# Weighted one-hots of a graph kernel's scatter, made by VectorE alone

## The chip, the cores and the metric

The kernel runs on one core of a Trainium2 chip. Times are device microseconds of one execution; the time of a kernel is the median of its runs. The engines are TensorE (PE in the profile; PEld is its weight load), VectorE (DVE), ScalarE (ACT), GpSimd (POOL) and SyncE (SP), which run side by side and wait for one another through semaphores.

## What is computed

Four graph layers over 3125 nodes of 256 features and 53125 edges, each followed by a residual and a layer norm. The third is an attention over edges, and the change lies in it:

```python
x_norm = _layernorm(x, ln_g, ln_b)
q, k, v = x_norm @ Wq.T + bq, x_norm @ Wk.T + bk, x_norm @ Wv.T + bv
dk = silu(edge_attr @ Wdk.T + bdk)
dv = silu(edge_attr @ Wdv.T + bdv)
attn = silu(sum(q[dst] * k[src] * dk, axis=1)) * cosine_cutoff(edge_weight)
msg = v[src] * dv * attn[:, None]
agg = segment_sum(msg, dst, num_segments=N)
out = agg @ Wo.T + bo
```

## The kernel before

`attention_edges` walks the edges, sorted by destination, in 440 steps of 128 edges (an edge in each partition), and takes G = 4 steps as a group: 110 groups. A Fori of two turns with 50 groups each and a tail of ten groups run on every engine. All edges of a step go to nodes of one tile of 128, so a step's sum per node is one matmul: the transposed one-hot matrix `hot` (edge by node, each row holding the edge's attention weight in its node's column) times the messages.

For group m each engine does, in the order of the code:

- **SyncE** loads the edge attributes (`attr`, a ring of five groups) and the destinations as a row for all partitions (`dst_all`).
- **GpSimd** issues, at L2084, one indirect DMA a step, which gathers k and v of the source nodes into `kv`, a ring of five groups. It waits for the message of five groups earlier (`messaged`), and every fifth group copies the next indices first.
- **TensorE** (`make`, then `scatter`) multiplies the attributes by the weights in three passes a step (L2100 to L2102) into `ps_d`, picks q of the destination with the one-hot `pick` (L2115) into `ps_q`; then, for the group before, clears a row with a small zero matmul (L2128) and multiplies `hot` with `message` (L2134) into `ps_m`. The scatter waits for `messaged` and, step by step, for `hots`.
- **ScalarE** (`turn`): `gate` turns the four scores into `attn` (L2168), `copy_later` copies part of the last group's sums from `ps_m` (L2187), `mark` makes `hot` from `spot_hot` times the weight (L2178, four activations), and `activate` makes `d_kv` = silu of `ps_d` for the next group (L2162, four activations).
- **VectorE** (`turn`): `pair` multiplies q by k (L2238, two), `score_steps` multiplies by dk and sums (L2246, four), `add` adds the last group's sums (L2267), `mark_spots` compares each edge's place with the node numbers, in f16, for the next group's four steps at once (L2225), `weigh` multiplies `attn` by the cutoff (L2252), `pick_places` makes `pick` two groups ahead (L2218), and `messages` multiplies v by dv (L2259).

Each engine runs its list in order, and nothing reorders it: a wait holds back everything behind it on its engine. Two chains tie VectorE and ScalarE together within a group: scores wait for the activations, the gate waits for the scores, the weights for the gate. `place` holds, per edge, the node's number within its tile, in f16; `node_of` holds the numbers 0 to 127 twice each in f16, side by side.

Of the kernel before, what the change touches and what calls it, by code (L numbers as in the profile page):

```python
# [8 lines left out]
F16 = mybir.dt.float16  # L9
BF16 = mybir.dt.bfloat16  # L10
I32 = mybir.dt.int32
ALU = mybir.AluOpType
ACT = mybir.ActivationFunctionType
# [1899 lines left out]
def attention_edges(nc, io, keep):  # L1913
# [10 lines left out]
    with Scope(nc, "edges") as outer:  # L1924

        place = outer.sb("place", [P, EDGE_STEPS], F16)
# [10 lines left out]
        with Scope(nc, "split") as sc:  # L1937
# [5 lines left out]
            def _(sp):  # L1943
# [3 lines left out]
                sp.dma_start(place[:, :], io["edge_places"]).then_inc(loaded, 16)  # L1947
# [21 lines left out]
        with Scope(nc, "edge") as sc:  # L1969
# [7 lines left out]
            spot_hot = sc.sb("spot_hot", [P, 2, G // 2, P, 2], F16)  # L1977
# [10 lines left out]
            (set_up, sources, spot_hots, hots, multiplied, q_picked, picks, activated, paired, scored, gated,  # L1988
             weighted, messaged, scattered, added, copied, stored, tick) = (sc.sem(n) for n in (
                 "set_up", "sources", "spot_hots", "hots", "multiplied", "q_picked", "picks", "activated", "paired",  # L1990
# [164 lines left out]
            def _(act):  # L2155
# [15 lines left out]
                def mark(g, m):  # L2171
                    act.wait_ge(weighted, g + m + 1)
                    act.sem_inc(tick, 1)
                    act.wait_ge(spot_hots, g + m + 1)
                    act.sem_inc(tick, 1)
                    for k in range(G):
                        slot = m % 2 * G + k
                        nc.scalar.activation(hot[:, slot, :], spot_hot[:, m % 2, k // 2, :, k % 2], ACT.Identity,  # L2178
                                             scale=weight[:, slot:slot + 1]).then_inc(hots, 1)

# [9 lines left out]
                def turn(g, m, value, more=True):  # L2190
                    gate(g, m)
                    copy_later(g, m - 1, value)
                    mark(g, m)
# [7 lines left out]
                mark(0, 0)  # L2201
# [11 lines left out]
            def _(dve):  # L2213
# [7 lines left out]
                def mark_spots(g, m):  # L2221

                    dve.wait_ge(hots, g * G + m * G + G)
                    pairs = [P, G // 2, P, 2]
                    nc.vector.tensor_tensor(  # L2225
                        spot_hot[:, m % 2, :, :, :], keep["node_of"][:, :, :].unsqueeze(1).broadcast_to(pairs),
                        place[:, bass.ds(g * G + m * G, G)].rearrange("p (m t) -> p m t", t=2).unsqueeze(
                            2).broadcast_to(pairs), ALU.is_equal).then_inc(spot_hots, 1)
# [41 lines left out]
                def turn(i, m, value, picks_on=True, more=True):  # L2270
# [5 lines left out]
                    if more:  # L2276
                        mark_spots(g, m + 1)
                    weigh(g, m)
                    if picks_on:
                        pick_places(g, m + 2)  # L2280
# [249 lines left out]
```

## Time and profile before

| | us |
|---|---|
| median of 3 runs | 2159.95 (2156.05 to 2160.06) |
| the profiled execution | 2158.09 |
| its span, first to last instruction | 2156.4 |
| busy: PE, DVE, ACT, POOL | 1743.3, 1320.8, 836.3, 594.6 |
| edge loop, first to last message (L2259) | 1210.8 to 1852.1 |

The busy times are those of the whole span, in which several stages with different limits follow one another; the edge loop is less than a third of it. What a change in the loop does is therefore read from the loop's own rows: a view of the timeline gives, for one engine, the start of an instruction, its duration, and in brackets the idle time before it. Instructions of one engine overlap a little, so the time that one takes in a row of them is the distance from start to start, less than its duration by some 0.08 us on VectorE.

### The profile page before, as it was taken

How to read it: one execution, taken by the hardware profiler on the slowest of the kernel's cores; microseconds unless marked ns; L12 is line 12 of the kernel's file. 1: busy time of each engine (PE TensorE's matmuls, PEld its weight loads, DVE VectorE, ACT ScalarE, POOL GpSimd, SP SyncE). 2: the span in 40 equal slices, each digit the busy share in tenths (PEclk: the TensorE clock that was granted, in tenths of full speed). 3: DMA queues.
4: the chain of work that ended last, by engine and by line, in shares of the span. 5: the costliest groups of instructions: out<-in, count | busy, mean ns of one | idle time of the engine just before them, and what ended most of it. 6: DMA issues, size and time to landing. Idle time of an engine off the chain costs nothing. (4 is left out here: it accounts for less than half of the span.)

```text
span 2156.4 us, 41861 instructions
## 1 busy us (share of the span) xinstructions
PE 1743.3 (81%) x9195; PEld 1049.5 (49%) x9196; DVE 1320.8 (61%) x3207; ACT 836.3 (39%) x1592; POOL 594.6 (28%) x578
## 2 busy tenths in 40 slices
PE   4666666599999889599667699997999999548974
PEld 2444444245655534355344365554566666334543
DVE  8777776434355311247667698887799998362016
ACT  2055565100012111123201587776688888311000
POOL 1000000011001000000020677777677777110001
PEclk8566666799999999899879899999999999789997
DMA  2000000883344543533133678777788877666524
GB/s 91 4 1 0 0 0 0 274 291 98 126 119 119 155 137 100 163 92 91 49 112 116 196 227 228 227 220 219 201 226 229 224 227 221 195 216 207 165 70 143
DMA packets 261478, 311.59 MB, mean 144 GB/s; under 512 B 82618, under 2 KB 222444, under 8 KB 261310
## 3 DMA queue, kind: packets, MB, share of 16 engines
q1 hardware_dynamic: 217421, 157.83, 25.2%
q0 software_dynamic: 43904, 151.94, 23.1%
q8 instruction: 69, 1.13, 0.2%
q14 instruction: 84, 0.68, 0.1%
HBM read 245.14 MB, written 64.54 MB: 144 GB/s over the span
## 5 line engine op out<-in xcount | busy, mean ns | idle before, releaser
L2084 POOL DMA_INDIRECT edge_kv<-kv,edge_src_now x440 | 494.2, 1123 | 151.9 <-issue 127.2
L2162 ACT ACTIVATE edge_d_kv<-edge_ps_d,third_d_scale 128x512 f32<-128x512 f32 x440 | 264.5, 681 | 9.9 <-PE edge_ps_d L2102 9.8
L1268 PE MATMUL layers_sums<-first_adj 128*128 128x512 f16 (+2 forms) x1200 | 231.5, 354 | 0.0
L2134 PE MATMUL edge_ps_m<-edge_message,edge_hot 128*128 128x256 f32 x880 | 220.6, 394 | 6.9
L641 ACT ACTIVATE first_adj<-build_part 128x1200 f32 x136 | 159.1, 1170 | 117.9 <-PE build_part L674 98.7
L2246 DVE SCALAR_TENSOR_TENSOR edge_prod<-edge_prod,edge_d_kv 128x256 f32<-128x256 f32 x440 | 180.8, 426 | 30.4
L2100 PE MATMUL edge_ps_d<-third_w_high,edge_attr 128*128 128x512 f16 x440 | 168.9, 384 | 18.7 <-issue 11.2
L1268 PEld LDWEIGHTS layers_sums<-first_adj 128*128 128x128 f16 x1200 | 117.4, 98 | 114.8 <-issue 8.0
L2134 PEld LDWEIGHTS edge_ps_m<-edge_message,edge_hot 128*128 128x128 f32 x880 | 154.0, 191 | 39.1 <-issue 0.4
L2238 DVE TENSOR_TENSOR edge_prod<-edge_ps_q,edge_kv 128x512 f32<-128x512 f32 x220 | 141.1, 682 | 50.2 <-DMA edge_kv<-kv,edge_src_now 24.9
L2101 PE MATMUL edge_ps_d<-third_w_low,edge_attr 128*128 128x512 f16 x440 | 168.3, 383 | 0.0
L2102 PE MATMUL edge_ps_d<-third_bias_parts,third_bias_row 128*128 128x512 f16 x440 | 168.3, 382 | 0.0
L917 PE MATMUL agg_sums<-second_adj,agg_parts 128*128 x800 | 137.8, 335 | 25.0 <-DVE agg_parts L840 25.0
L1268 PE MATMUL layers_sums<-first_adj,layers_held 128*128 128x512 f16 (+2 forms) x700 | 138.4, 360 | 23.0 <-DVE layers_held L1335 23.0
L674 PE MATMUL build_part<-build_col_hot,build_row_hot 128*128 128x200 f16 x816 | 146.6, 336 | 0.0
L2178 ACT ACTIVATE edge_hot<-edge_spot_hot,edge_weight 128x128 f32<-128x128 f16 x440 | 139.2, 390 | 0.4 <-DVE edge_weight L2252 0.4
L2259 DVE TENSOR_TENSOR edge_message<-edge_kv,edge_d_kv 128x1024 f32<-128x1024 f32 x110 | 133.7, 1216 | 0.0
L917 PEld LDWEIGHTS agg_sums<-second_adj,agg_parts 128*128 128x128 f16 x800 | 78.3, 98 | 84.5 <-issue 29.0
L668 PE MATMUL build_part<-build_zero 128*128 128x200 f16 x136 | 42.7, 314 | 93.6 <-ACT first_adj L641 86.3
L2115 PE MATMUL edge_ps_q<-edges_q_parts,edge_pick 128*128 x880 | 114.1, 273 | 0.0
L1268 PEld LDWEIGHTS layers_sums<-first_adj,layers_held 128*128 128x128 f16 x700 | 68.9, 99 | 90.9 <-issue 26.0
L2187 ACT ACTIVATE third_total<-edge_ps_m 128x768 f32 x110 | 89.2, 811 | 53.0 <-DVE third_total L2267 52.7
(340 smaller groups left out, 2489.3 us busy)
## 6 DMA issues: line engine op xcount, KB each, us to landing
adj_copy<-first_adj SPq DMA_DIRECT2D x5, 3200.0 KB
second_adj<-adj_copy SPq DMA_DIRECT2D x6, 2500.0 KB, 9.9
edge_dst_all<-dst_place SPq DMA_DIRECT2D x110, 128.0 KB
edge_attr<-attr_parts SPq DMA_DIRECT2D x440, 32.0 KB
first_tables<-attr_t POOLq DMA_DIRECT2D x32, 416.0 KB, 4.0
first_tables<-attr_t SPq DMA_DIRECT2D x64, 208.0 KB, 2.7
attr_parts<-first_tables SPq DMA_DIRECT2D x128, 104.0 KB, 2.5
edge_kv<-kv,edge_src_now POOLq DMA_INDIRECT x440
```

The source lines that it names most:

```text
L641: nc.scalar.activation(later.rearrange("p s (j w) -> p j s w", w=BUILD_W), part[:, m % 2, 2 * SLOT_COLS:].rearrange("p (j c) -> p j c", c= ...
L674: last = nc.tensor.matmul(part[:, g % 2, bass.ds(at[k], BUILD_COLS)], row_hot[:, slot, k // 2, :, k % 2], col_hot[:, slot, k // 2, :, k % ...
L917: last = nc.tensor.matmul(ps[:, par, h, 0:CHUNK], parts[:, s, part, h * P:(h + 1) * P], adj[:, s, bass.ds((j * 2 + par) * CHUNK, CHUNK)], ...
L1268: last = nc.tensor.matmul(sums[:, g % 2, h, 0:width(c)], parts(p, s)[:, part * D + h * P:part * D + (h + 1) * P], matrix(p, c, s), start=( ...
L2084: nc.gpsimd.indirect_dma_start(kv[:, step, :], None, io["kv"], bass.IndirectOffsetOnAxis(ap=src_now[:, turn, step:step + 1], axis=0), boun ...
L2100: nc.tensor.matmul(ps_d[:, k, :], attr[:, slot * G + k, :], w_high[:, :], start=True, stop=False)
L2101: nc.tensor.matmul(ps_d[:, k, :], attr[:, slot * G + k, :], w_low[:, :], start=False, stop=False)
L2102: nc.tensor.matmul(ps_d[:, k, :], bias_row[:, :], bias_parts[:, :], start=False, stop=True).then_inc(multiplied, 1)
L2134: last = nc.tensor.matmul(to, hot[:, m % 2 * G + k, :], message[:, m % 2 * G + k, :], start=(k == 0), stop=True, skip_group_check=True)
L2162: nc.scalar.activation(d_kv[:, m % 2 * G + k, :], ps_d[:, k, :], ACT.Silu, scale=d_scale[:, 0:1]).then_inc(activated, 1)
L2238: nc.vector.tensor_tensor(prod[:, two:two + 2, :], ps_q[:, b, :, :], kv[:, slot * G + 2 * b:slot * G + 2 * b + 2, 0:D], ALU.mult).then_inc ...
L2246: nc.vector.scalar_tensor_tensor(prod[:, slot, :], prod[:, slot, :], 1.0, d_kv[:, slot, 0:D], ALU.mult, ALU.mult, accum_out=score[:, slot: ...
```

## The change

ScalarE's four weighting activations and VectorE's f16 one-hot of four steps go, and with them `spot_hot` and its semaphore. In their place VectorE makes each step's `hot` in one tensor_scalar, (node number == place) times weight, with two column scalars, `place` and `weight`. [...] The four stand right behind `weigh` and wait for it, and stand ahead of `pick_places` and `messages`; `mark_spots` had stood ahead of `weigh`, one group earlier.

```diff
+        place_f16 = outer.sb("place_f16", [P, EDGE_STEPS], F16)
+        place = outer.sb("place", [P, EDGE_STEPS])
...
-                def mark(g, m):
-                    act.wait_ge(weighted, g + m + 1)
-                    act.sem_inc(tick, 1)
-                    act.wait_ge(spot_hots, g + m + 1)
-                    act.sem_inc(tick, 1)
-                    for k in range(G):
-                        slot = m % 2 * G + k
-                        nc.scalar.activation(hot[:, slot, :], spot_hot[:, m % 2, k // 2, :, k % 2], ACT.Identity,
-                                             scale=weight[:, slot:slot + 1]).then_inc(hots, 1)
...
-                def mark_spots(g, m):
-
-                    dve.wait_ge(hots, g * G + m * G + G)
-                    pairs = [P, G // 2, P, 2]
-                    nc.vector.tensor_tensor(
-                        spot_hot[:, m % 2, :, :, :], keep["node_of"][:, :, :].unsqueeze(1).broadcast_to(pairs),
-                        place[:, bass.ds(g * G + m * G, G)].rearrange("p (m t) -> p m t", t=2).unsqueeze(
-                            2).broadcast_to(pairs), ALU.is_equal).then_inc(spot_hots, 1)
+                def mark(g, m):
+
+                    dve.wait_ge(weighted, g + m + 1)
+                    for k in range(G):
+                        slot = m % 2 * G + k
+                        nc.vector.tensor_scalar(hot[:, slot, :], keep["node_of"][:, :, 0],
+                                                place[:, bass.ds(g * G + m * G + k, 1)], weight[:, slot:slot + 1],
+                                                ALU.is_equal, ALU.mult).then_inc(hots, 1)
...
                     if value is not None:
                         add(g, m - 1, value)
-                    if more:
-                        mark_spots(g, m + 1)
                     weigh(g, m)
+                    mark(g, m)
                     if picks_on:
                         pick_places(g, m + 2)
                     messages(g, m)
...
-                mark_spots(0, 0)
+                nc.vector.tensor_copy(place[:, :], place_f16[:, :]).then_inc(placed, 1)
+                dve.wait_ge(placed, 1)
```

How the instructions stand on VectorE, in a turn of the loop's body, from the add to the message, before (ISA and REGISTER_ALU are register and wait instructions):

```order
L2267 SCALAR_TENSOR_TENSOR third_total<-third_total,edges_same,edge_ps_m 128x256
L2225 ISA
L2225 TENSOR_TENSOR edge_spot_hot<-all_node_of,edges_place 128x512
L2252 ISA
L2252 TENSOR_TENSOR edge_weight<-edge_attn,edges_cut 128x4
L2217 REGISTER_ALU
L2218 TENSOR_SCALAR edge_pick<-edge_dst_all,all_partition 128x512
L2259 TENSOR_TENSOR edge_message<-edge_kv,edge_d_kv 128x1024
```

and the same place after the change, whose line numbers are lower by 8 to 12:

```order
L2255 SCALAR_TENSOR_TENSOR third_total<-third_total,edges_same,edge_ps_m 128x256
L2240 ISA
L2240 TENSOR_TENSOR edge_weight<-edge_attn,edges_cut 128x4
L2214 REGISTER_ALU
L2214 TENSOR_SCALAR edge_hot<-all_node_of,edges_place,edge_weight 128x128
L2214 ISA
L2214 TENSOR_SCALAR edge_hot<-all_node_of,edges_place,edge_weight 128x128
L2214 ISA
L2214 TENSOR_SCALAR edge_hot<-all_node_of,edges_place,edge_weight 128x128
L2214 ISA
L2214 TENSOR_SCALAR edge_hot<-all_node_of,edges_place,edge_weight 128x128
L2205 REGISTER_ALU
```

One instruction between add and weights has gone, and four, each with a register instruction, stand between weights and pick.

On ScalarE, from the gate to the first activation of the next group, before:

```order
L2168 ACTIVATE edge_attn<-edge_score,all_q_scale 128x4
L2187 REGISTER_ALU
L2187 ISA
L2187 ACTIVATE third_total<-edge_ps_m 128x768
L2178 ACTIVATE edge_hot<-edge_spot_hot,edge_weight 128x128 x4
L2158 REGISTER_ALU
L2160 REGISTER_ALU
L2162 ACTIVATE edge_d_kv<-edge_ps_d,third_d_scale 128x512
```

and after:

```order
L2168 ACTIVATE edge_attn<-edge_score,all_q_scale 128x4
L2177 REGISTER_ALU
L2177 ISA
L2177 ACTIVATE third_total<-edge_ps_m 128x768
L2158 REGISTER_ALU
L2160 REGISTER_ALU
L2162 ACTIVATE edge_d_kv<-edge_ps_d,third_d_scale 128x512
```

The four activations between copy and activations have gone; the rest keeps its place.

## Rows read from the trace of the kernel before

**Rows 1.** One line's instructions (L2259), up to 1501 and from 1520 us.

```profile
L2259 DVE TENSOR_TENSOR edge_message<-edge_kv,edge_d_kv x51: 1204/1217/1230, 1210.8 to 1500.5; 128x1024 f32<-128x1024 f32 x51
...
L2259 DVE TENSOR_TENSOR edge_message<-edge_kv,edge_d_kv x59: 1204/1216/1243, 1523.6 to 1852.1; 128x1024 f32<-128x1024 f32 x59
```

**Rows 2.** Timeline of DVE, one group: start us, duration us, instruction.

```profile
1704.98 1.22 DVE L2259 TENSOR_TENSOR edge_message<-edge_kv,edge_d_kv 128x1024 f32<-128x1024 f32 x1
1706.12 1.28 DVE L2238 TENSOR_TENSOR edge_prod<-edge_ps_q,edge_kv 128x512 f32<-128x512 f32 x2
...
1709.07 0.42 DVE L2246 SCALAR_TENSOR_TENSOR edge_prod<-edge_prod,edge_d_kv 128x256 f32<-128x256 f32 x1
...
1709.53 0.48 DVE L2267 SCALAR_TENSOR_TENSOR third_total<-third_total,edges_same,edge_ps_m 128x256 f32 x1
1709.93 0.42 DVE L2225 TENSOR_TENSOR edge_spot_hot<-all_node_of,edges_place 128x512 f16<-128x512 f16 x1
1710.27 0.19 DVE L2252 TENSOR_TENSOR edge_weight<-edge_attn,edges_cut 128x4 f32<-128x4 f32 x1
1710.38 0.34 DVE L2218 TENSOR_SCALAR edge_pick<-edge_dst_all,all_partition 128x512 f16<-128x512 f16 x1
1710.64 1.21 DVE L2259 TENSOR_TENSOR edge_message<-edge_kv,edge_d_kv 128x1024 f32<-128x1024 f32 x1
```

**Rows 3.** Timeline of DVE, last group.

```profile
1848.88 1.29 DVE L2238 TENSOR_TENSOR edge_prod<-edge_ps_q,edge_kv 128x512 f32<-128x512 f32 x2 [1.24 <-DMA edge_kv<-kv,edge_src_now]
1850.08 0.42 DVE L2246 SCALAR_TENSOR_TENSOR edge_prod<-edge_prod,edge_d_kv 128x256 f32<-128x256 f32 x1
...
1851.12 0.42 DVE L2246 SCALAR_TENSOR_TENSOR edge_prod<-edge_prod,edge_d_kv 128x256 f32<-128x256 f32 x1
...
1852.00 0.16 DVE L2252 TENSOR_TENSOR edge_weight<-edge_attn,edges_cut 128x4 f32<-128x4 f32 x1
```

**Rows 4.** Timeline of ACT, the group of rows 2.

```profile
1704.76 0.81 ACT L2187 ACTIVATE third_total<-edge_ps_m 128x768 f32 x1 [0.38 <-DVE third_total L2267]
1705.46 1.27 ACT L2178 ACTIVATE edge_hot<-edge_spot_hot,edge_weight 128x128 f32<-128x128 f16 x4
1706.63 2.40 ACT L2162 ACTIVATE edge_d_kv<-edge_ps_d,third_d_scale 128x512 f32<-128x512 f32 x4
1709.62 0.30 ACT L2168 ACTIVATE edge_attn<-edge_score,all_q_scale 128x4 f32<-128x4 f32 x1 [0.59 <-DVE edge_prod L2246]
```

**Rows 5.** Timeline of PE, then its group by line: count | busy us, mean ns | idle.

```profile
1706.35 0.17 PE L2128 MATMUL edge_ps_m<-edge_zero 128*128 128x8 f16 x1
...
1712.00 0.17 PE L2128 MATMUL edge_ps_m<-edge_zero 128*128 128x8 f16 x1
...
L2128 PE MATMUL edge_ps_m<-edge_zero 128*128 128x8 f16 x110 | 18.3, 167 | 21.1 <-DVE edge_message L2259 20.5
```

**Rows 6.** Groups by line, from 1199 us to the loop's end: POOL.

```profile
L2084 POOL DMA_INDIRECT edge_kv<-kv,edge_src_now x436 | 489.9, 1124 | 149.9 <-issue 125.3 <-POOL edge_src_now L2078 18.4 <-DVE edge_message L2259 6.2
```

**Rows 7.** Timeline of DVE: other stages' tensor_scalars with two column scalars.

```profile
13.41 1.29 DVE L267 TENSOR_SCALAR prep_away_e<-prep_step_no,prep_ends 104x440 f16<-104x440 f16 x4
...
16.79 1.69 DVE L267 TENSOR_SCALAR prep_away_b<-prep_step_no,prep_ends 104x816 f16<-104x816 f16 x4
...
1926.91 1.71 DVE L1001 TENSOR_SCALAR attn_result<-attn_y,attn_mean_var,attn_inverse 128x256 f32 x5 [1.42 <-POOL attn_inverse L1010]
```

**Rows 8.** Timeline of ACT and of DVE, a weigh that waited for its gate.

```profile
1715.58 0.30 ACT L2168 ACTIVATE edge_attn<-edge_score,all_q_scale 128x4 f32<-128x4 f32 x1 [0.87 <-DVE edge_prod L2246]
...
1716.00 0.16 DVE L2252 TENSOR_TENSOR edge_weight<-edge_attn,edges_cut 128x4 f32<-128x4 f32 x1
```

**Rows 9.** Timeline of DVE: operations that wait for the one before.

```profile
1177.29 0.15 DVE L536 TENSOR_SCALAR qkv_bits<-qkv_top 128x1 int32<-128x1 int32 x1
1177.48 0.15 DVE L538 TENSOR_SCALAR qkv_exponent<-qkv_bits 128x1 int32<-128x1 int32 x1
```

**Rows 10.** Timeline of POOL and of DVE, a pick during a gather's issue.

```profile
1642.13 1.01 POOL L2084 DMA_INDIRECT edge_kv<-kv,edge_src_now  x1 [0.30 <-issue]
...
1642.66 0.57 DVE L2218 TENSOR_SCALAR edge_pick<-edge_dst_all,all_partition 128x512 f16<-128x512 f16 x1
```

More of the change, by code:

```diff
@@ L1924, in attention_edges @@
     with Scope(nc, "edges") as outer:
-        place = outer.sb("place", [P, EDGE_STEPS], F16)
+        place_f16 = outer.sb("place_f16", [P, EDGE_STEPS], F16)
+        place = outer.sb("place", [P, EDGE_STEPS])
         cut = outer.sb("cut", [P, EDGE_STEPS])
@@ L1946, in _ @@
                 sp.dma_start(packed[:, :], io["edge_groups"].rearrange("(o s) -> o s", o=1)).then_inc(loaded, 16)
-                sp.dma_start(place[:, :], io["edge_places"]).then_inc(loaded, 16)
+                sp.dma_start(place_f16[:, :], io["edge_places"]).then_inc(loaded, 16)
                 sp.dma_start(cut[:, :], io["edge_cuts"]).then_inc(loaded, 16)
@@ L1976, in attention_edges @@
             d_kv = sc.sb("d_kv", [P, U, 2 * D])
-            spot_hot = sc.sb("spot_hot", [P, 2, G // 2, P, 2], F16)
             hot = sc.sb("hot", [P, U, P])
@@ L1987, in attention_edges @@
             gathered, attr_in, dst_in = sc.sems("gathered", RING), sc.sems("attr_in", RING), sc.sems("dst_in", 2)
-            (set_up, sources, spot_hots, hots, multiplied, q_picked, picks, activated, paired, scored, gated,
+            (set_up, sources, placed, hots, multiplied, q_picked, picks, activated, paired, scored, gated,
              weighted, messaged, scattered, added, copied, stored, tick) = (sc.sem(n) for n in (
-                 "set_up", "sources", "spot_hots", "hots", "multiplied", "q_picked", "picks", "activated", "paired",
+                 "set_up", "sources", "placed", "hots", "multiplied", "q_picked", "picks", "activated", "paired",
                  "scored", "gated", "weighted", "messaged", "scattered", "added", "copied", "stored", "tick"))
@@ L2192, in turn @@
                     copy_later(g, m - 1, value)
-                    mark(g, m)
                     if more:
@@ L2200, in _ @@
                 gate(0, 0)
-                mark(0, 0)
                 activate(0, 1, range(G))
@@ L2268, in add, with turn @@
                                                    ALU.add).then_inc(added, 1)
-                def turn(i, m, value, picks_on=True, more=True):
+                def turn(i, m, value, picks_on=True):
                     g = i * BODY
@@ L2297, in _ @@
                 for m in range(TAIL - 1):
-                    turn(LOOPS - 1, m + 1, values[m], picks_on=m + 3 < TAIL, more=m + 2 < TAIL)
+                    turn(LOOPS - 1, m + 1, values[m], picks_on=m + 3 < TAIL)
                 add(LAST, TAIL - 1, values[TAIL - 1])
```

## The prediction

> **What bounds the kernel now.** I first looked for the stage. The span is 2156.4 us, and the edge loop with its 110 groups of four steps fills about 641 us of it: the message multiplications, one per group, start from 1210.8 to 1500.5 (51 of them, so 50 periods of 5.79 us), then comes a gap of 23.1 us at the loop's back edge, then 59 more from 1523.6 to 1852.1 (58 periods of 5.66 us) [rows 1]. The change touches nothing outside this loop but one cast.
>
> Next the timeline of VectorE in one group [rows 2]. From one message (1704.98) to the next (1710.64) are 5.66 us: the pair products 1.14 us after it, the fourth score 2.95 us after these, the add, the place one-hots, the weights, the picks, the message. The four scores should be read against an unhindered group: in the last one, pairs to first score take 1.20 us and a score 0.347 us ((1851.12 - 1850.08) / 3) [rows 3], together 2.24 us up to the fourth score's start, against 2.95 us in rows 2. VectorE thus waits 0.7 us a group there, and for ScalarE: its four activations run 1706.63 to 1709.03 and the fourth score starts at 1709.07 [rows 2, 4].
>
> ScalarE's own ring closes through that wait: gate 0.30, copy (0.70 to the next start), weighted one-hots (1.17), activations (2.40), fourth score, gate again 0.55 us after it [rows 2, 4]. So ScalarE's one-hots, 1.17 us per group, do stand on the path. This is what the change takes away. But two others are nearly as late. TensorE repeats in 5.65 us (1706.35 to 1712.00), and within that idles 0.19 us on average (21.1 us over 110) before its zero matmul, nearly all for the message [rows 5]; its floor is thus near 5.45 us. GpSimd, which issues the gathers of k and v, spends 489.9 us busy and 149.9 us idle on 436 issues, of which 125.3 are its own issue time and only 6.2 a wait for messages [rows 6]; with 7 us for copying indices that is 5.94 us per group of four. It is slower than VectorE. VectorE lives on the lead of five groups that the ring of buffers allows, and which GpSimd wins back in the 23 us gap. In the last group VectorE idled 1.24 us for such a gather [rows 3].
>
> **Part by part.** *ScalarE loses four activations a group*: its ring falls from about 5.55 to 4.4 us and binds no more. The scores then start unhindered, 0.7 us earlier. *VectorE loses the place one-hots*, 0.34 us from start to start (1709.93 to 1710.27), *and gains four tensor_scalars of 128 columns with two column scalars*. No such shape is in the trace. The nearest rows are tensor_scalars with two column scalars: 440 f16 columns take (1.29 - 0.38) / 3 = 0.303 us from start to start, 816 take (1.69 - 0.49) / 3 = 0.401 us, so 0.26 ns a column above a fixed 0.189 us; 256 f32 columns take (1.71 - 0.41) / 4 = 0.325 us, 0.53 ns a column above the same fixed part [rows 7]. The new one reads every second f16 and writes f32, so I take the f32 rate: 0.189 + 128 x 0.00053 = 0.257 us, 1.03 us for four. Upper bound: a step of two costs it the double rate, 1.07 ns a column: 0.325 us each, 1.30 us for four. Lower bound: the f16 rate, 0.222 us each, 0.89 us.
>
> Here the Trainium skill speaks for the change: "VectorE: DVE Perf Modes", section "The TRN2 errata — SBUF-src ops pay a fixed extra latency per instruction", prices an SBUF operation at 58 cycles plus columns over the rate. By it the four would be some 0.51 us, an estimate, and the sum would fall to a group of 5.4 us, below today's. Rows 7, with 0.325 us for 256 columns where the same formula gives 0.19, speak against it; I go by the rows.
>
> *The wait for the gate comes into the open.* Now, add and place one-hots cover it. The gate begins 0.55 us after the fourth score's start (1709.07 to 1709.62) and lasts 0.30 [rows 2, 4]. The add ends its slot about 0.35 + 0.40 = 0.75 us after that start, so it covers all but 0.1 us. From the gate's end to the weights: 0.12 us within the loop (1715.88 to 1716.00), where the wait compares with a register [rows 8]; in the last group the same stretch is shorter, 1851.12 to 1852.00 from fourth score to weights, 0.88 us against 0.97 [rows 3]. Behind the waiting weights stand, on VectorE, all the one-hots, the picks and the message, and TensorE's scatter waits for the last.
>
> *A new wait on itself*: the first one-hot waits until the weights are written. In a chain of one-column operations that wait for each other, 0.15 us long, the next starts 0.19 us after the one before [rows 9]. With the register instruction that the order shows ahead of it (some 0.09 us, the difference of 0.12 and the 0.03 us of the last group) I take 0.28 us from weights to one-hot; bounds 0.19 and 0.30.
>
> VectorE's group, from message to message: 1.14 + 1.20 + 1.04 (three scores) + 0.85 (to the gate's end) + 0.12 + 0.28 + 1.03 + 0.26 (pick to message) = **5.92 us**, with no slack in it. Before, the same path without waits was 1.14 + 1.20 + 1.39 + 0.40 + 0.34 + 0.11 + 0.26 = 4.84 us: the change adds 1.1 us to an engine that had 0.8 us of slack.
>
> *Meeting GpSimd.* A pick normally takes 0.35 us; the one at 1642.66 took 0.57, begun 0.53 us into a gather issue (1642.13, itself undisturbed at 1.01) [rows 10]. So this kind of operation is held up to 0.22 us when it begins in the latter half of an issue. Today that meets one short operation a group; afterwards 1.3 us of them, nearly as long as the 1.48 us between two issues (645.6 us over 435), so about one hold a group of 0 to 0.22 us. I take 0.1. The group is then **6.02 us** in the loop, and 5.84 us in the last ten groups, whose waits are with constants (0.09 us less twice).
>
> *What hides nowhere, what hides.* The cast of the places (440 columns, under 1 us with its wait) lies where VectorE waits for the first q products: nothing. If that cover were gone it would cost 1 us once. TensorE at 5.45 to 5.65 us and ScalarE at 4.4 follow. GpSimd at 5.94 is a hair faster than VectorE, so it stays at the ring's end and seldom makes it wait; its 23 us gap stays.
>
> **The sum**, against the profiled execution of 2158.1 us (span 2156.4; the median of the runs is 2159.95, the profiled one lies between their ends): first loop 50 x 6.02 - 289.7 = +11.3; second 48 x 6.02 + 10 x 5.84 - 328.5 = +18.9; first group's one-hots ahead of the first message, less the last scatter's wait on ScalarE, +0.8. Together +31, of which I leave 1 to waits for GpSimd's gathers that the longer group swallows. The forecast is 2158.1 + 30 = **2188 us**.
>
> **Rivals.** (A) *Short side of the terms*: no holds, self-wait 0.19, the gate half covered: 5.8 us a group. The gathers' 5.9 then decide the first loop (+2 us), the second costs 48 x 5.82 + 57.5 - 328.5 = +8: 2169 us. For it: GpSimd is the slower engine now. Chance 0.14. (B) *The step of two halves the rate*: +0.27 us x 108 = +29 on the forecast, 2217 us. For it: no row has a step of two. Chance 0.14. (C) *The one-hots starve the gather issue*: each gather issue waits out the whole run of one-hots, 1.03 us a group. GpSimd then needs about 6.9 us a group, 109 x 6.9 = 752 against 645.6 us: 2264 us. Against it: the issue at 1642.13 lasted 1.01 us with the pick inside it [rows 10]. The Trainium skill states this mechanism in "SBUF — State Buffer", section "Who interferes with whom": an operation in a 2-port mode locks GpSimd out for its whole length; by that rule the gathers would be the bound. The row shows VectorE held instead, so a low chance: 0.06. (D) *Not slower*: a one-hot costs about half of what I take, 0.13 us. VectorE's group is then 5.4 us, ScalarE no longer binds, and the gather issue decides everywhere, at the pace at which it ends today (last gather at 1844 us). 2156 us, no gain to be had. It decides from a one-hot below 0.18 us. Chance 0.05. (The change doing something else than it says is covered by none: the order shows four one-hots a group on VectorE and none on ScalarE.)
>
> **Numbers.** Forecast 0.61 (2178 to 2198), A 0.14, B 0.14, C 0.06, D 0.05. A range from 2168 to 2222 holds the forecast, B and most of A. A measurement of this kernel tells about 0.2% from no change, 4.3 us: slower by more 0.93, within 0.04, faster 0.03.
>
> **What would show it.** In the profile after: one-hots on VectorE 0.26 us apart (0.32 for B, 0.13 for D), 0.34 us long each; weights some 0.97 us after the fourth score; scores 0.35 us apart with activations done well before; messages 6.0 us apart in both loops, evenly; more picks or one-hots at 0.4 to 0.6 us than today's few; ScalarE idle before its gate; gather issues still near 1.12 us on average, GpSimd waiting for messages far longer than 6 us (under C they grow towards 1.4). Wrong would be a gap between messages that stays at 5.6, or VectorE idle for gathers in most groups.

## The result and the profile after

| | before | after |
|---|---|---|
| median of the runs, us | 2160.01 (2156.05 to 2160.49) | 2195.61 (2190.66 to 2200.04) |
| profiled execution, us | 2158.09 | 2195.05 |
| its span | 2156.4 | 2193.4 |
| first loop, 50 message periods | 289.7 | 308.7 |
| gap at the back edge | 23.1 | 25.9 |
| second loop and tail, 58 periods | 328.5 | 346.5 |

After takes 1.0168 of before, 95% interval [1.0143, 1.0193]: slower by 35.6 us. The edge loop holds all of it. Its first message starts 1.1 us earlier and what follows its last one is 1.6 us shorter, so 19.0 + 2.8 + 18.0 - 1.1 - 1.6 = 37.1 us, the spans' difference of 37.0.

The message's instructions, up to 1530 and from 1530 us (before: [rows 1]):

```profile
L2247 DVE TENSOR_TENSOR edge_message<-edge_kv,edge_d_kv x51: 1204/1212/1224, 1209.7 to 1518.4; 128x1024 f32<-128x1024 f32 x51
...
L2247 DVE TENSOR_TENSOR edge_message<-edge_kv,edge_d_kv x59: 1205/1212/1223, 1544.2 to 1890.7; 128x1024 f32<-128x1024 f32 x59
```

Read it as starts: 308.7 / 50 = 6.17 us a group in the first loop, (1890.7 - 1544.2) / 58 = 5.97 in the rest. The two loops thus differ more than before (5.79 and 5.66).

Now VectorE's timeline in one group of the second loop (before: [rows 2]):

```profile
1701.19 1.22 DVE L2247 TENSOR_TENSOR edge_message<-edge_kv,edge_d_kv 128x1024 f32<-128x1024 f32 x1
1702.33 1.28 DVE L2226 TENSOR_TENSOR edge_prod<-edge_ps_q,edge_kv 128x512 f32<-128x512 f32 x2
1703.53 0.41 DVE L2234 SCALAR_TENSOR_TENSOR edge_prod<-edge_prod,edge_d_kv 128x256 f32<-128x256 f32 x1
...
1704.56 0.42 DVE L2234 SCALAR_TENSOR_TENSOR edge_prod<-edge_prod,edge_d_kv 128x256 f32<-128x256 f32 x1
...
1705.10 0.48 DVE L2255 SCALAR_TENSOR_TENSOR third_total<-third_total,edges_same,edge_ps_m 128x256 f32 x1
1705.54 0.16 DVE L2240 TENSOR_TENSOR edge_weight<-edge_attn,edges_cut 128x4 f32<-128x4 f32 x1
1705.84 1.12 DVE L2214 TENSOR_SCALAR edge_hot<-all_node_of,edges_place,edge_weight 128x128 f32<-128x128 f16 x4
1706.88 0.34 DVE L2206 TENSOR_SCALAR edge_pick<-edge_dst_all,all_partition 128x512 f16<-128x512 f16 x1
1707.14 1.22 DVE L2247 TENSOR_TENSOR edge_message<-edge_kv,edge_d_kv 128x1024 f32<-128x1024 f32 x1
```

From message to message: 1.14 to the pairs, 1.20 to the scores, 1.03 to the fourth, 0.98 to the weights, 0.30 to the first one-hot, 1.04 for the four (each (1.12 - 0.34) / 3 = 0.26 us from start to start), 0.26 for the pick: 5.95 us. There is no idle mark in these rows, yet two of the distances are longer than the work in them. Fourth score and add alone would take 0.35 + 0.39 = 0.74 of the 0.98, and the weights take some 0.14 where what follows does not need them (both measured further down, with the message first). These two uncovered waits, 0.24 and 0.16 us, are what an eye that looks only for brackets would miss. The first is set by the gate (below: 1705.12 + 0.30, then 0.12 to the weights), with another right behind it: the add starts 0.54 us after the score, not 0.35, and ends its slot at 1705.49.

ScalarE and GpSimd over the same time (before: [rows 4, 10]), two fences:

```profile
1700.64 2.42 ACT L2162 ACTIVATE edge_d_kv<-edge_ps_d,third_d_scale 128x512 f32<-128x512 f32 x4
1705.12 0.30 ACT L2168 ACTIVATE edge_attn<-edge_score,all_q_scale 128x4 f32<-128x4 f32 x1 [2.06 <-DVE edge_prod L2234]
```

```profile
1701.23 2.06 POOL L2084 DMA_INDIRECT edge_kv<-kv,edge_src_now  x1 [0.30 <-issue]
1703.60 1.23 POOL L2084 DMA_INDIRECT edge_kv<-kv,edge_src_now  x1 [0.30 <-issue]
1705.13 1.01 POOL L2084 DMA_INDIRECT edge_kv<-kv,edge_src_now  x1 [0.30 <-issue]
1706.45 1.01 POOL L2084 DMA_INDIRECT edge_kv<-kv,edge_src_now  x1 [0.30 <-issue]
1707.76 1.48 POOL L2084 DMA_INDIRECT edge_kv<-kv,edge_src_now  x1 [0.30 <-issue]
```

ScalarE now idles 2.06 us before its gate, where it had 0.59 in [rows 4]. GpSimd's issue at 1701.23 began 0.04 us after the message of 1701.19 and took 2.06 us instead of 1.01; the one at 1707.76, 0.62 us into a message, took 1.48; the one at 1706.45, which began inside the one-hots and reached into the message, took 1.01. So the message lengthens an issue that begins under it, and the new one-hots don't.

The groups by line, from 1199 us to the loop's end (count | busy us, mean ns | idle before, by releaser; before: [rows 5, 6]):

```profile
L2084 POOL DMA_INDIRECT edge_kv<-kv,edge_src_now x435 | 523.2, 1203 | 154.3 <-issue 125.5 <-POOL edge_src_now L2078 18.4 <-DVE edge_message L2247 10.3
...
L2226 DVE TENSOR_TENSOR edge_prod<-edge_ps_q,edge_kv 128x512 f32<-128x512 f32 x220 | 140.8, 680 | 31.1 <-PE edge_ps_q L2115 23.8 <-DMA edge_kv<-kv,edge_src_now 6.6 <-issue 0.7
...
L2214 DVE TENSOR_SCALAR edge_hot<-all_node_of,edges_place,edge_weight 128x128 f32<-128x128 f16 x440 | 124.2, 353 | 14.4 <-DVE edge_weight L2240 1.0
...
L2168 ACT ACTIVATE edge_attn<-edge_score,all_q_scale 128x4 f32<-128x4 f32 x110 | 32.7, 297 | 241.2 <-DVE edge_prod L2234 232.3 <-issue 8.8
...
L2128 PE MATMUL edge_ps_m<-edge_zero 128*128 128x8 f16 x110 | 18.3, 166 | 50.4 <-DVE edge_message L2247 50.3
```

An issue now takes 1203 ns on average, 1124 in [rows 6]; TensorE waits 50.3 us for messages, 20.5 in [rows 5]. One row of VectorE's timeline shows what the longer issues lead to, in the first loop:

```profile
1388.11 1.29 DVE L2226 TENSOR_TENSOR edge_prod<-edge_ps_q,edge_kv 128x512 f32<-128x512 f32 x2 [1.72 <-DMA edge_kv<-kv,edge_src_now]
```

The first gather that VectorE waits for comes at 1362 us, this one at 1388. Up to there the distances are mostly 5.94 to 5.96 us. The last 21 periods of the first loop take 133.2 us, 6.34 each: the lead has been used up, and GpSimd sets the pace. That the second loop escapes is a matter of how it starts. Counted from the rows, GpSimd is 3.5 groups ahead of VectorE when the first loop's second message starts, and 5.0, the whole ring, when the second loop's first does, since it catches up in the gap. VectorE begins to wait where some 2 are left, which the second loop reaches only near its end.

### The profile page after: what moved, and what is told of

Its sections match the earlier page's. It is cut to its first block and busy times, and to the rows that moved or that the text cites. A ratio compares the mean times of both kernels' runs of the same rounds, so it can differ in the third digit from the quotient of the medians.

```text
span 2193.4 us, 41832 instructions
## 1 busy us (share of the span) xinstructions
PE 1753.0 (80%) x9195; PEld 1052.3 (48%) x9196; DVE 1387.9 (63%) x3538; ACT 710.3 (32%) x1152; POOL 628.4 (29%) x578
## 3 DMA queue, kind: packets, MB, share of 16 engines
q1 hardware_dynamic: 217421, 157.83, 24.9%
q0 software_dynamic: 43904, 151.94, 23.1%
## 5 line engine op out<-in xcount | busy, mean ns | idle before, releaser
L2084 POOL DMA_INDIRECT edge_kv<-kv,edge_src_now x440 | 528.6, 1201 | 156.5 <-issue 127.8
L2100 PE MATMUL edge_ps_d<-third_w_high,edge_attr 128*128 128x512 f16 x440 | 169.1, 384 | 18.9 <-issue 12.8
L2234 DVE SCALAR_TENSOR_TENSOR edge_prod<-edge_prod,edge_d_kv 128x256 f32<-128x256 f32 x440 | 159.7, 417 | 0.0
L2214 DVE TENSOR_SCALAR edge_hot<-all_node_of,edges_place,edge_weight 128x128 f32<-128x128 f16 x440 | 124.2, 353 | 14.4 <-DVE edge_weight L2240 1.0
L917 PEld LDWEIGHTS agg_sums<-second_adj,agg_parts 128*128 128x128 f16 x800 | 78.7, 99 | 84.1 <-issue 28.6
L2168 ACT ACTIVATE edge_attn<-edge_score,all_q_scale 128x4 f32<-128x4 f32 x110 | 32.7, 297 | 241.2 <-DVE edge_prod L2234 232.3
```

Of the source, the lines that this page charges most:

```text
L917: last = nc.tensor.matmul(ps[:, par, h, 0:CHUNK], parts[:, s, part, h * P:(h + 1) * P], adj[:, s, bass.ds((j * 2 + par) * CHUNK, CHUNK)], ...
L2084: nc.gpsimd.indirect_dma_start(kv[:, step, :], None, io["kv"], bass.IndirectOffsetOnAxis(ap=src_now[:, turn, step:step + 1], axis=0), boun ...
L2100: nc.tensor.matmul(ps_d[:, k, :], attr[:, slot * G + k, :], w_high[:, :], start=True, stop=False)
L2234: nc.vector.scalar_tensor_tensor(prod[:, slot, :], prod[:, slot, :], 1.0, d_kv[:, slot, 0:D], ALU.mult, ALU.mult, accum_out=score[:, slot: ...
```

## The experiments

Theory: two uncovered waits in VectorE's group (scores to weights, weights to one-hots) make the loss, and a GpSimd that is slower than before keeps the first loop bound by gathers; ScalarE's relief brings little, since TensorE and GpSimd stand right behind it. Rivals, in turn: ScalarE had been the bound (its part alone then gains much); it is the one-hots' mere length on VectorE (no order of the same work then helps); the gather issues hold VectorE and set the second loop too. Message starts of all kernels, us (the position of the message within a group shifts the gap alone where it was moved, so the gap stands with the period behind it):

| | first loop, 50 | gap and next | 48 more (mean) | last 9 |
|---|---|---|---|---|
| before | 289.7 | 29.8 | 270.3 (5.63) | 51.5 |
| after | 308.7 | 33.3 | 286.6 (5.97) | 52.4 |
| ScalarE's part alone | 295.4 | 32.2 | 261.4 (5.45) | 51.7 |
| VectorE's part alone | 313.3 | 32.0 | 298.9 (6.23) | 53.9 |
| after, pick between | 305.4 | 31.6 | 285.9 (5.96) | 52.6 |
| after, message first | 291.0 | 28.6 | 265.2 (5.53) | 51.6 |
| before, plain loads | 281.3 | 31.3 | 270.4 (5.63) | 50.3 |
| after, plain loads | 298.5 | 32.7 | 285.9 (5.96) | 52.0 |
| pick between, plain loads | 290.2 | 33.0 | 278.0 (5.79) | 51.7 |
| message first, indices ahead | 278.9 | 29.4 | 265.4 (5.53) | 50.0 |
| before, indices ahead | 282.2 | 30.7 | 270.1 (5.63) | 50.3 |
| after, indices ahead | 299.8 | 33.4 | 286.5 (5.97) | 52.1 |
| before, message first | 317.6 | 28.4 | 301.7 (6.29) | 56.3 |
| the same, indices ahead | 316.8 | 29.2 | 301.9 (6.29) | 56.3 |

### ScalarE's part alone

On the changed kernel, nobody makes the one-hots:

```diff
                 def mark(g, m):
-                    dve.wait_ge(weighted, g + m + 1)
-                    for k in range(G):
...
+                    dve.sem_inc(hots, G)
...
+                nc.vector.memset(hot[:, :, :], 0.0).then_inc(placed, 1)
```

> The changed kernel with the four one-hots on VectorE left out: the one-hot tiles are filled with zeros once ahead of the loop, so every message is summed with weight zero, and ScalarE's half of the change stands alone. My theory: before the change GpSimd's gather issue (5.94 us a group) bound the loop as much as ScalarE's ring (5.6 us) did. With VectorE's path at 4.7 us and ScalarE's at 4.4 us the loop still takes 5.7 to 5.9 us a group: 2150 to 2162 us. Rival: ScalarE's ring alone bound the loop before; then TensorE's 5.45 us a group is next and the time falls to about 2130 us.

Measured: 2153.70 us against 2157.20, 0.9981 [0.9968, 0.9993]. Its messages, and VectorE's pair products:

```profile
L2242 DVE TENSOR_TENSOR edge_message<-edge_kv,edge_d_kv x51: 1204/1212/1221, 1210.5 to 1505.9; 128x1024 f32<-128x1024 f32 x51
...
L2242 DVE TENSOR_TENSOR edge_message<-edge_kv,edge_d_kv x59: 1205/1212/1226, 1531.6 to 1851.2; 128x1024 f32<-128x1024 f32 x59
```

```profile
L2221 DVE TENSOR_TENSOR edge_prod<-edge_ps_q,edge_kv 128x512 f32<-128x512 f32 x220 | 141.7, 686 | 96.4 <-DMA edge_kv<-kv,edge_src_now 52.1 <-PE edge_ps_q L2115 42.9 <-issue 0.9
```

Taking 1.17 us a group off ScalarE, and all one-hots off VectorE, is worth 3.5 us. The first loop is even longer (295.4 against 289.7), with 52.1 us of waits for gathers against 24.9 before. The second runs at TensorE's 5.45 us; TensorE is busy for all of 1600 to 1700 us. So the first loop (5.91 us a group) went as the theory had it, and the second as the rival. ScalarE was the latest of several, and no bound worth removing alone.

### VectorE's part alone

On the kernel before, VectorE makes the four new one-hots too, into a tile that nobody reads:

```diff
+                def idle_marks(g, m):
+                    dve.wait_ge(weighted, g + m + 1)
+                    for k in range(G):
+                        slot = m % 2 * G + k
+                        nc.vector.tensor_scalar(spare[:, slot, :], keep["node_of"][:, :, 0],
+                                                place_f32[:, bass.ds(g * G + m * G + k, 1)], weight[:, slot:slot + 1],
+                                                ALU.is_equal, ALU.mult).then_inc(spared, 1)
...
                     weigh(g, m)
+                    idle_marks(g, m)
```

> The kernel before, with ScalarE's one-hots kept, plus the four tensor_scalars of the change on VectorE at the same place, written to a tile that nobody reads. My theory (VectorE's serial path sets the loop): 1.14 + 1.20 + 1.39 + 0.40 + 0.34 + 0.29 + 1.03 + 0.26 = 6.05 us a group, so 2195 to 2205 us, as slow as the changed kernel or a little slower, since the place one-hots stay. Rival (the loss comes from something else that the change moves, such as the scatter's waits or ScalarE's order): near 2160 us.

Measured: 2212.94 us, 1.0258 [1.0240, 1.0277], +55.7 us. The direction was expected, the size missed: a group takes 6.23 us in the second loop, not 6.05. The step that was missing is the add. It starts 0.47 us (median) after the fourth score here and in after, 0.40 before, and where the message comes first (below) always 0.35. Here add and old one-hot stand between score and weights, 0.47 + 0.39 + 0.34 = 1.20, and the weights come 1.23 us after the score (median): the gate is covered, the add's delay is not. It fits a wait for TensorE's scatter, whose eight matmuls start behind the message. With plain loads in place of gathers (below) the changed kernel has the same 0.47, and its adds start 0.31 us (median) after the scatter's last matmul ends by the profile, nearly always; with the message first that matmul has ended 1.09 us before the add, and the delay is gone. No run took the scatter away by itself. The 0.05 us of the kernel before, whose scatter ended 0.96 us ahead of the add, are not explained by it. The parts' effects (-3.5 and +55.7) don't sum to the whole change's +35.6: this kernel still carries VectorE's old one-hot, 0.34 us a group, which in part covers the gate.

### The pick between weights and one-hots

On the changed kernel, to put other work between the weights and what waits for them:

```diff
                     weigh(g, m)
-                    mark(g, m)
                     if picks_on:
                         pick_places(g, m + 2)
+                    mark(g, m)
                     messages(g, m)
```

> The changed kernel with the picks moved between the weights and the one-hots, so that 0.26 us of work stands in the 0.29 us in which the first one-hot waits for the weights. My theory: messages 5.77 us apart instead of 5.95 in the second loop, -10 us there, and in the first loop as much as GpSimd allows: 2178 to 2186 us. Rival (GpSimd's issue, slowed by the one-hots to 6.28 us a group, bounds both loops): no change, 2195 us.

Measured: 2192.45 us, 1.0158 [1.0140, 1.0175]: nearly nothing gained, and above the expected range. The picks of after and of this kernel (lowest/median/highest ns) say why:

```profile
L2206 DVE TENSOR_SCALAR edge_pick<-edge_dst_all,all_partition x57: 336/342/410, 1544.0 to 1879.2; 128x512 f16<-128x512 f16 x57
```

```profile
L2206 DVE TENSOR_SCALAR edge_pick<-edge_dst_all,all_partition x57: 341/555/583, 1541.3 to 1876.1; 128x512 f16<-128x512 f16 x57
```

The median pick now takes 555 ns. Timelines of POOL and of VectorE in one group of this kernel:

```profile
1702.95 1.01 POOL L2084 DMA_INDIRECT edge_kv<-kv,edge_src_now  x1 [0.30 <-issue]
...
1703.50 0.55 DVE L2206 TENSOR_SCALAR edge_pick<-edge_dst_all,all_partition 128x512 f16<-128x512 f16 x1
1703.97 1.10 DVE L2214 TENSOR_SCALAR edge_hot<-all_node_of,edges_place,edge_weight 128x128 f32<-128x128 f16 x4
```

The pick begins 0.55 us into an issue and is held 0.21 us, as in [rows 10], but here in most groups: the phase between the engines repeats. The order saved some 0.17 us and lost it again.

### Plain loads in place of the gathers

To take the issues' part out, GpSimd loads a group's rows with one plain DMA, in the kernel before, the changed one and the one with the pick between. The gather is left out of what these three compute.

```diff
-                        for k in range(G):
-                            step = first * G + k
-                            nc.gpsimd.indirect_dma_start(
-                                kv[:, step, :], None, io["kv"],
...
+                        nc.gpsimd.dma_start(
+                            kv[:, first * G:first * G + G, :],
+                            io["kv"][0:G * P, :].rearrange("(k p) f -> p k f", p=P)).then_inc(gathered[first], 16)
```

VectorE's wait for `gathered` counts one DMA a group instead of four.

> The kernel before with the gathers left out: GpSimd issues one plain copy of 512 fixed rows of k and v per group instead of four indirect DMAs, so the values are wrong and GpSimd has almost nothing to do. My theory: with GpSimd out of the way, ScalarE's ring of 5.55 to 5.6 us a group shows in both loops: first loop 280 us instead of 290, second 275 instead of 277: 2145 to 2150 us. Rival (GpSimd never bound): loops unchanged, 2157 us.

> The changed kernel with the same plain copies instead of gathers. My theory: VectorE's path of 5.92 to 5.95 us a group in both loops: first loop 297 us instead of 309, second 291 to 292 instead of 294: 2180 to 2184 us. No one-hot or pick longer than 0.36 us. If the first loop's excess over the second (6.17 against 6.00 us a group) were VectorE's own, it would stay: 2195 us.

> The order of weights, picks, one-hots, message (as in e3_pick_between), again with plain copies instead of gathers. My theory: the 0.18 us that this order saves in the wait for the weights was given back in e3_pick_between because the pick now began 0.53 us into a gather issue and was held 0.2 us; without gather issues the group takes 5.77 us, 0.15 to 0.18 less than in e6_after_plain: 2162 to 2167 us. Rival (the order saves nothing by itself): same as e6_after_plain.

Measured, against a before of 2158.63 us: 2150.74 (0.9961 [0.9942, 0.9980]), 2192.75 (1.0153 [1.0115, 1.0191]) and 2171.12 us (1.0060 [1.0037, 1.0082]). Messages of the last two, the changed kernel first:

```profile
L2244 DVE TENSOR_TENSOR edge_message<-edge_kv,edge_d_kv x59: 1214/1218/1225, 1541.0 to 1886.3; 128x1024 f32<-128x1024 f32 x59
```

```profile
L2244 DVE TENSOR_TENSOR edge_message<-edge_kv,edge_d_kv x59: 1215/1218/1224, 1532.8 to 1870.1; 128x1024 f32<-128x1024 f32 x59
```

and the picks of the last one:

```profile
L2203 DVE TENSOR_SCALAR edge_pick<-edge_dst_all,all_partition x57: 346/353/354, 1531.5 to 1857.8; 128x512 f16<-128x512 f16 x57
```

Three things follow. Without issues the changed kernel's second loop keeps its 5.96 us, and that of the kernel before its 5.63, so gathers and their holds make nothing of the loss there. The changed kernel's first loop falls from 308.7 to 298.5 us: those 10 us come from the gather issues. But the first loop of the kernel before becomes 8.4 us shorter too (289.7 to 281.3), so of the 19.0 us that the change costs in the first loop, 17.2 are there without a single gather: GpSimd lengthens the first loop of both kernels, and adds only 1.8 us to their difference. (As a whole the changed kernel gained less than the 11 to 16 us forecast, since its first message comes 7.6 us later, at 1217.3; why isn't known.) And the pick between is now worth 16.0 us from first to last message (669.0 against 653.0 in the profiled executions; 21.6 by the medians, of which the changed kernel's rests on two runs), 0.16 us a group in the second loop. That agrees with the hold: with the issues gone the median pick is 353 ns, and a group takes 5.79 us. Of the three times, the first is at the upper edge of its expected range, the second 9 and the third 4 us above theirs.

### The message first

On the changed kernel the message, which needs neither weights nor one-hots, goes ahead of all three:

```diff
+                    messages(g, m)
                     weigh(g, m)
-                    mark(g, m)
                     if picks_on:
                         pick_places(g, m + 2)
-                    messages(g, m)
+                    mark(g, m)
```

> The changed kernel with the message ahead of the weights (it doesn't need them), then weights, picks, one-hots, so that neither the gate nor the weights are waited for. My theory: VectorE's path is 1.20 + 1.04 + 0.75 + 1.14 + 0.11 + 0.26 + 1.03 = 5.53 us; GpSimd's 5.9 us then binds as before the change: 2155 to 2168 us. If GpSimd stays at its 6.28 us a group because four one-hots a group stretch its issues: about 2190 us.

Measured: 2151.68 us, 0.9965 [0.9951, 0.9980]: a little below the kernel before and below the range expected, and 43.9 us below the changed one with the same instructions. VectorE's timeline:

```profile
1699.97 1.22 DVE L2247 TENSOR_TENSOR edge_message<-edge_kv,edge_d_kv 128x1024 f32<-128x1024 f32 x1
1701.10 0.21 DVE L2240 TENSOR_TENSOR edge_weight<-edge_attn,edges_cut 128x4 f32<-128x4 f32 x1
1701.24 0.34 DVE L2206 TENSOR_SCALAR edge_pick<-edge_dst_all,all_partition 128x512 f16<-128x512 f16 x1
1701.50 1.10 DVE L2214 TENSOR_SCALAR edge_hot<-all_node_of,edges_place,edge_weight 128x128 f32<-128x128 f16 x4
...
1705.10 0.47 DVE L2255 SCALAR_TENSOR_TENSOR third_total<-third_total,edges_same,edge_ps_m 128x256 f32 x1
1705.49 1.22 DVE L2247 TENSOR_TENSOR edge_message<-edge_kv,edge_d_kv 128x1024 f32<-128x1024 f32 x1
```

The gate runs under the message, the add starts 0.35 us after the fourth score, weights to pick is 0.14 us, the pick covers the rest, and a group is 5.52 us: VectorE is busy 99.76 of the 100 us from 1600. With the same four one-hots, which stood behind the weights in a kernel 0.3 us a group slower than before, a group is now 0.1 us shorter than before. The rival of their mere length is out. The distance at the back edge is 16.8 us instead of 23.1, but most of that shifts with the message's place in the group: with the period behind it, the gap is 28.6 against 29.8. The gain over before lies in the second loop (265.2 against 270.3).

### Indices copied a group ahead

Each fifth group GpSimd copies indices and then idles 0.88 us for its own copy, where the issues otherwise stand 0.30 apart. In four kernels the copy (`take`) is issued one group ahead, the last round being written out:

```diff
+                        if first == RING - 1 and then is not None:
+                            take(then, 1 - turn)
                         for k in range(G):
```

> The order of e4_message_first, plus GpSimd copies the next twenty indices one group ahead instead of right before it needs them. GpSimd then saves the 0.6 us of waiting for its own copy every fifth group, 0.12 us a group. My theory: VectorE's path (5.52) no longer binds much, GpSimd's pace does in the first loop: 291 falls to about 286 us, and the second to about 275: 2143 to 2149 us. Rival (GpSimd's pace doesn't bind in this order): 2151 us.

> The kernel before, with GpSimd's indices copied a group ahead and nothing else changed. My theory: GpSimd's pace bound the first loop (290 us against the 281 us that ScalarE's ring allows, by e5_before_plain); with 0.12 us a group less it comes down to 283 to 286, the second loop stays at 277: 2150 to 2154 us. Rival (the gain of e8_first_prefetch comes from GpSimd alone): 2138 us.

> The changed kernel with the same prefetch of indices. My theory: VectorE's path of 5.95 us a group binds, GpSimd only lengthened the first loop from 298 to 309 us; with the prefetch the first loop takes about 300 us and the second stays at 294: 2184 to 2188 us. Rival (GpSimd binds both loops): 2170 us or less.

With the message first: **2135.68 us, 0.9882 [0.9857, 0.9907]**. On the kernel before: 2147.08, 0.9937 [0.9912, 0.9962]. On the changed one: 2188.84, 1.0139 [1.0114, 1.0164]. Messages of the fastest, and its gather issues:

```profile
L2257 DVE TENSOR_TENSOR edge_message<-edge_kv,edge_d_kv x51: 1206/1212/1219, 1208.4 to 1487.3; 128x1024 f32<-128x1024 f32 x51
...
L2257 DVE TENSOR_TENSOR edge_message<-edge_kv,edge_d_kv x59: 1205/1210/1221, 1505.0 to 1832.1; 128x1024 f32<-128x1024 f32 x59
```

```profile
L2085 POOL DMA_INDIRECT edge_kv<-kv,edge_src_now x437 | 467.4, 1070 | 143.0 <-issue 128.7 <-DVE edge_message L2257 12.5 <-POOL edge_src_now L2072 1.8
```

All three gain in the first loop (12.1, 7.5 and 8.9 us) and none in the 48 periods of the second, as a bound by GpSimd in the first loop alone would have it. The first two gained 7 and 3 us more than the best end of their expected ranges, the third came 1 us above its own. The change itself costs 17.6 us in the first loop here (299.8 against 282.2), much as with plain loads. In the fastest no gather is waited for, and both loops run at VectorE's 5.5 us.

### The message first in the kernel before

Is it the order alone that gains? The same order, with ScalarE's one-hots:

```diff
                     if more:
                         mark_spots(g, m + 1)
+                    messages(g, m)
                     weigh(g, m)
                     if picks_on:
                         pick_places(g, m + 2)
-                    messages(g, m)
```

> The kernel before with only the message moved ahead of the weights, no one-hots moved. My theory: the gain of e4_message_first over before (6 us, all in the gap between the loops, 16.8 instead of 23.1 us) comes from this order and not from the one-hots' move: the gap falls to 17 to 18 us, the loops stay at 290 and 277 us: 2151 to 2153 us. Rival (the one-hots on VectorE bring the gain): 2157 us.

> The kernel before with both: message ahead of the weights and indices a group ahead, one-hots still shared by VectorE and ScalarE. My theory: ScalarE's ring of 5.6 us remains, so first loop 281 to 284, gap 18, second 277: 2140 to 2145 us, a little slower than e8_first_prefetch (2135.7 us), where ScalarE's ring is 4.4 us. If it is as fast as that or faster, the move of the one-hots is worth nothing even where its cost is covered.

Measured: 2215.45 us, 1.0263 [1.0238, 1.0287], and 2216.30, 1.0266 [1.0238, 1.0293]. Both expectations missed by over 60 us. ScalarE's timeline of the first:

```profile
1700.77 0.81 ACT L2187 ACTIVATE third_total<-edge_ps_m 128x768 f32 x1 [0.51 <-DVE third_total L2267]
1702.10 1.28 ACT L2178 ACTIVATE edge_hot<-edge_spot_hot,edge_weight 128x128 f32<-128x128 f16 x4 [0.52 <-DVE edge_weight L2252]
1703.28 2.39 ACT L2162 ACTIVATE edge_d_kv<-edge_ps_d,third_d_scale 128x512 f32<-128x512 f32 x4
1706.26 0.30 ACT L2168 ACTIVATE edge_attn<-edge_score,all_q_scale 128x4 f32<-128x4 f32 x1 [0.59 <-DVE edge_prod L2246]
```

and VectorE's:

```profile
1701.73 0.16 DVE L2252 TENSOR_TENSOR edge_weight<-edge_attn,edges_cut 128x4 f32<-128x4 f32 x1
...
1703.98 0.43 DVE L2246 SCALAR_TENSOR_TENSOR edge_prod<-edge_prod,edge_d_kv 128x256 f32<-128x256 f32 x1 [0.59 <-ACT edge_d_kv L2162]
```

The weights come 1.14 us later, behind the message; ScalarE's one-hots wait for them (0.52 us idle), its activations stand behind those, and VectorE's scores wait for the activations (0.59). The ring through ScalarE closes at 6.29 us. So, in these kernels, the order pays only with the one-hots on VectorE. ScalarE's 1.17 us, worth 3.5 us in the old order, are what allows the message to stand ahead of the weights, and the change as made did not use that. The gap's reading in the first expectation was wrong too: it is the shift with the message's place (17.1 us here, but 28.4 with the period behind it).

## Why the prediction was right, and where it missed

Forecast 2188 us, measured 2195.6: the direction and the main mechanism held (VectorE's group of 5.92 us, made by the waits and the one-hots), and one step, GpSimd's pace, missed by some 10 us. Its terms, in us:

| term | forecast | measured |
|---|---|---|
| first loop | 301.0, +11.3 | 308.7, +19.0 |
| gap | unchanged | +2.8 |
| second loop and tail | 347.4, +18.9 | 346.5, +18.0 |
| start, end, gather waits | -0.2 | -2.7 |

- **A one-hot, 0.257 us: right.** 0.26. The f32 rate above the fixed part of [rows 7] held, and the f16 source with a step of two cost no more (rival B, 0.325, is out). The Trainium skill's price ("VectorE: DVE Perf Modes", section "The TRN2 errata — SBUF-src ops pay a fixed extra latency per instruction"), an estimate of 0.13 us each, is half of the 0.26 that the trace shows. With the measured value rival D falls too.
- **The open wait for the gate, 0.97: right.** 0.98 in the group shown, 0.97 as median. That the add covers all but 0.1 of it was right too, but through an add that starts later than forecast (0.47 after the score, not 0.35), which the gate hides.
- **Weights to one-hot, 0.28: right.** 0.30, the upper bound.
- **Holds of VectorE, 0.1 us a group: over-sized.** 25 of the 440 one-hots and 8 picks took over 0.4 us (8 picks before), by 4.7 us above the medians in all: 0.04 us a group. The group without holds was put at 5.92, the usual distance is 5.95 and the second loop's mean 5.97. The estimate assumed that the phase between issues and one-hots spreads evenly; it mostly repeats, and in this kernel picks and one-hots mostly lie where nothing holds them. With the pick between, it repeated at the bad place.
- **GpSimd "at 5.94 is a hair faster than VectorE": the step that failed.** Its 5.94 was taken over from before as if it were its own. It is not: an issue that begins under a VectorE operation with two SBUF inputs is held, and with the new order issues begin earlier under the message. Counted from both traces' rows: 99 issues began under a message in after, with 57.0 us in all above 1.01 us each, and 98 with 30.8 us before; under scores 109 with 21.4 us and 122 with 14.7; under the new one-hots 93 with 0.4. Under pair products and adds, which read one tensor from PSUM and one from SBUF, 94 issues of after lost 0.2 us together. In both kernels an issue that begins in the first 1.07 us of a message ends 2.10 us after the message's start (2.08 to 2.13), so the earlier it begins the more it loses: the median one begins 0.62 us into the message in after, 0.93 before. So GpSimd needs 4 x 1.571 = 6.28 us a group (from its first issue to its last), 5.93 before; its lead over VectorE is gone by 1362 us, and the first loop takes 7.7 us more than forecast. Plain loads give 10.2 us of that loop back, earlier copies of the indices 8.9.
- **Luck in the sum.** The holds put some 6 us too much into it, GpSimd's pace some 9 us too little, and the gap, taken as unchanged, 2.8 too little. 1.8 of these are weights that wait longer for the gate at the back edge (6.92 us against 5.09), the wait that the prediction saw within the loop and not there. The errors cancel in part, so the time came out nearer than its parts.
- **Rival C, the one-hots starve the issues:** out, by the 93 issues with 0.4 us. That VectorE's operations do lengthen issues was the right family and the wrong member: the message does. The Trainium skill has this rule too, in "SBUF — State Buffer", section "Who interferes with whom": a VectorE instruction with two SBUF inputs contends with a GpSimd instruction that reads SBUF. The trace agrees, with 2.06 us for the issue of 1701.23, which reads its indices from `src_now` in SBUF. The prediction weighed only the section's other rule, on the 2-port modes.
- **Rival A, short terms:** out; every term of the group but the holds came within 0.02 us of its middle or above.
- **What would show it:** weights, one-hot distance, early activations and ScalarE's idle time came as listed. Even messages in both loops, issues near 1.12 us and GpSimd waiting for messages far longer than 6 us did not: 6.17 and 5.97 us, 1.20 us, 10.3 us. All three misses are the one failed step. Held picks and one-hots became more, 33 instead of 8, but far from one a group.

Open stays why the issues fall earlier under the message in the new order (the counts show that they do; the phase wasn't derived), whether the scatter alone delays the add, what sets the 13.1 us that VectorE waits for q products at the back edge (its pairs of 1532.67; 12.6 before the change), and the late first message with plain loads.

## What to carry to other kernels

Where work moves onto an engine with some slack, ask first what it waits for there and what had covered that wait: here the moved one-hots by themselves fitted into VectorE's slack, the two waits that they uncovered, 0.4 us a group, made the loss, and the same instructions with a long independent operation ahead of them beat the kernel before. Test such an order on both kernels, as it may pay only together with the move. And a neighbouring engine's pace that lies within a few per cent of the bound is no constant: work out how it is held, and by which operation, before calling it faster. Nor is a slowed engine's time the change's loss at once: it bound the first loop before as well.

## What the runs showed of the hardware that was not expected

- A gather issue that begins under a VectorE tensor_tensor with both inputs in SBUF is held: 2.06 us instead of 1.01 when it began 0.04 us into a 1.22 us message, 1.48 when it began 0.62 us into one, always to some 2.10 us after the message's start. Four issues of the changed kernel that began 0.02 to 0.18 us ahead of a message took 2.12 to 2.31 us as well. Issues that begin under a four-piece run of one-hots (one SBUF tensor input) hardly lose: 93 of them 0.4 us together.
- The other way round, a pick that begins about 0.55 us into an issue takes 0.55 to 0.57 us instead of 0.34, while the issue keeps its 1.01. Without issues the median is 0.35.
- The phase between GpSimd's issues and VectorE's operations can repeat from group to group: in one order 100 of 108 picks took under 0.4 us, in another 41.
- An operation that depends on the weights before it starts 0.30 us after them, an independent one 0.12 to 0.14 us. GpSimd waiting for its own copy idles 0.88 us, where it otherwise idles 0.30 between issues.
